# A Mamba-style mixer on one core: the projection weights' high and low parts move to the odd quarters

## What was changed

In the loops over quarters of ScalarE and of GpSimd, `split_tile` (the making of `w_hi`, and of `w_lo`) leaves the head of the even quarters. It now stands in the odd quarters: on ScalarE behind the first tap or the tanh of that quarter, on GpSimd at the quarter's head. What was done at the head of quarter 2i + 2 is so done in quarter 2i + 1, in front of that quarter's `decay` on ScalarE and of `times_b_c` on GpSimd. Tile 1 of a group is made in the last quarter of the group before, and in the first group by the prologue.

```diff
@@ scalar: group
                     for t in range(QUARTERS):
-                        if t % 2 == 0 and (t > 0 or late) and not (ends and t == QUARTERS - 2):
-                            split_tile(g, t // 2 + 1)
                         if kind(t)[2] is None:
                             tanh_half(g, t)
                         else:
                             first_tap(g, t)
+                        if t % 2 == 1 and not (ends and t >= QUARTERS - 3):
+                            split_tile(g, t // 2 + 2)
                         if t and kind(t - 1)[2] is not None:
                             tanh_half(g, t - 1)
```

## The computation

```python
proj = einsum('bsd,ed->bse', xn, in_proj_w)        # z (gate), x, B, C and dt
hBC = silu(causal_conv4(proj_xBC) + conv_b)        # per channel, 4 taps
dt = clip(softplus(dt + dt_bias), 0, 100)
A_cum = cumsum(dt * A)                             # inside a chunk
L = exp(segsum(dt * A))                            # decays from token s to token l
Y = (C B^T * L) @ (x * dt) + carried_states + D * x
g = Y * silu(gate)
out = rmsnorm_per_group(g) * norm_w
return x + out @ out_proj_w.T + feed_forward(xn)
```

## The kernel as it stood

| what | value |
|---|---|
| runs | 1593.64, 1592.47, 1593.52 us; median 1593.52 us |
| profiled execution | 1595.16 us, span 1593.4 us |
| granted TensorE clock, mean | 0.998 |
| PE busy | 1565.5 us (98%) |
| DVE busy | 1320.1 us (83%) |
| ACT busy | 1178.1 us (74%) |
| POOL busy | 1048.6 us (66%) |

### One profiled run, no edit

The page is one execution under the profiler, slowest core; times in us unless marked ns, Lnnn a source line. Parts: engine busy times, 40 slices in busy tenths (PEclk is TensorE's granted clock), DMA queues, the critical chain, the costliest instruction groups (busy, mean ns, idle before and its releaser), DMA issues.

```text
span 1593.4 us, 24887 instructions
## 1 busy us (share of the span) xinstructions
PE 1565.5 (98%) x8188; PEld 1234.9 (77%) x8188; DVE 1320.1 (83%) x1826; ACT 1178.1 (74%) x2880; POOL 1048.6 (66%) x674
## 2 busy tenths in 40 slices
PE   6999999999999999999999999999999999999998
PEld 5877777787777877787777877787777877787776
DVE  7972778898988898888988898888988798888986
ACT  5522698868887688858887688858887788858885
POOL 0500378866877577866886577857876677856776
PEclk9999999999999999999999999999999999999999
DMA  7000334332333433422333333333343334323331
GB/s 286 2 26 34 104 120 133 120 87 92 120 120 107 123 109 121 125 92 80 121 123 113 114 118 120 122 90 99 120 128 106 112 111 127 116 91 102 120 111 66
DMA packets 112256, 172.45 MB, mean 108 GB/s; under 512 B 10400, under 2 KB 44192, under 8 KB 112128
## 3 DMA queue, kind: packets, MB, share of 16 engines
q1 hardware_dynamic: 112128, 170.87, 34.2%
HBM read 150.64 MB, written 20.19 MB: 107 GB/s over the span
## 4 chain that ended last, share of the span: by engine, by line
PE 68%; DVE 7%; ACT 5%; DMA 4%; POOL 3%; issue 2%; SPq 1%; ACTq 0%; DVEq 0%
PE ps L961 38%; PE ps L1024 6%; PE ps L1022 6%; PE ps L1023 6%; PE ps L977 5%; DMA parked<-x_blocks 3%; PE ps L981 2%; DMA c_row<-decays 2%; PE ps L995 2%; DVE wo_lo L1353 2%; DVE cv L1261 1%; ACT dec L1164 1%; DVE xdt L1325 1%; PE ps L1005 1%; POOL dec L1509 1%
## 5 line engine op out<-in xcount | busy, mean ns | idle before, releaser
L1509 POOL TENSOR_TENSOR dec<-dec,cb 128x768 f32<-128x768 f32 x256 | 488.0, 1906 | 222.4 <-ACT dec L1174 221.0
L1261 DVE SCALAR_TENSOR_TENSOR cv<-ps,par,cv 128x510 f32<-128x510 f32 (+2 forms) x456 | 339.5, 745 | 119.8 <-ACT cv L1148 109.1
L961 PE MATMUL ps<-xn_hi,w_hi 128*128 128x512 f32 x1152 | 323.6, 402 | 4.7 <-POOL w_lo L1499 3.6
L1164 ACT ACTIVATE dec<-c_row,tok_g 128x128 f32<-128x128 f32 x1024 | 325.3, 392 | 0.9 <-issue 0.9
L961 PE MATMUL ps<-xn_lo,w_hi 128*128 128x512 f32 x1152 | 316.7, 397 | 0.0
L961 PE MATMUL ps<-xn_hi,w_lo 128*128 128x512 f32 x1152 | 316.1, 396 | 0.0
L961 PEld LDWEIGHTS ps<-xn_hi,w_lo 128*128 128x128 f32 x1152 | 217.2, 189 | 52.7
L961 PEld LDWEIGHTS ps<-xn_lo,w_hi 128*128 128x128 f32 x1152 | 216.5, 188 | 52.9
L961 PEld LDWEIGHTS ps<-xn_hi,w_hi 128*128 128x128 f32 x1152 | 209.1, 188 | 49.7 <-POOL w_lo L1499 6.3
L1499 POOL TENSOR_TENSOR w_lo<-w_raw,w_hi 128x512 fp32r<-128x512 f32 x142 | 187.4, 1320 | 39.8 <-ACT w_hi L1121 39.8
L1518 POOL TENSOR_TENSOR g_lo<-zs,g_hi 128x512 fp32r<-128x512 f32 x94 | 142.9, 1520 | 104.6 <-ACT g_hi L1185 104.6
(11 more groups left out here) (160 smaller groups left out, 2511.1 us busy)
## 6 DMA issues: line engine op xcount, KB each, us to landing
c_row<-decays SPq DMA_DIRECT2D x128, 512.0 KB, 4.3
w_raw<-w_in SPq DMA_DIRECT2D x145, 260.0 KB, 3.5
wo_raw<-w_out SPq DMA_DIRECT2D x32, 513.0 KB, 3.7
parked<-x_blocks SPq DMA_DIRECT2D x62, 256.0 KB, 3.4
x_rows<-parked SPq DMA_DIRECT2D x248, 64.0 KB, 2.0
raw_g<-w_gate SPq DMA_DIRECT2D x4, 688.0 KB, 10.8
raw_u<-w_up SPq DMA_DIRECT2D x4, 688.0 KB, 15.1
raw_d<-w_down SPq DMA_DIRECT2D x3, 768.0 KB, 18.4
```

Source lines behind the costliest of these rows:

```text
L961: mm = pe.matmul(ps[:, t % 3, :], w[:, tile % 2, k, :], v[:, k, n * HT:(n + 1) * HT], start=(w is w_hi and v is xn_hi and k == 0), stop=(w ...
L1164: down = act.activation(dec[:, d, 2 * b + e, 2 * z, :], c_row[:, u % 2, e, c:c + P], ACT.Relu, bias=c_g[:, t, h:h + 1], scale=-1.0)
L1261: tap = dve.scalar_tensor_tensor(out=cur, in0=taps_view(ps[:, t % 3, :], 0, S - d), scalar=par[:, tile, 3 - d:4 - d], in1=cur, op0=ALU.mul ...
L1509: pool.tensor_tensor(v, v, cb[:, 2 * n + b, :, :].rearrange("p c l -> p (c l)") .unsqueeze(1).to_broadcast([P, 2, 3 * P]), ALU.mult).then_ ...
```

## Expected

The prediction took TensorE to bound the kernel where the change acts. Its terms, 3.6 - 0.7 - 0.9 = 2.0 us gained, gave a forecast of 1591.5 us, range 1588.5 to 1595.5 us.

## On the chip

Run time went up by 3.4%.

| | before | after |
|---|---|---|
| median | 1593.40 us (1592.47 to 1593.64, 4 runs) | 1646.92 us (1646.10 to 1648.08, 4 runs) |
| ratio after / before | | 1.034, 95% interval 1.0328 to 1.0352 |
| span of the profiled execution | 1593.4 us | 1645.6 us |
| PE busy | 1565.5 us | 1579.3 us |
| DVE busy | 1320.1 us | 1392.6 us |

The account below looks back on a forecast made before the run.

Parts of the forecast that it names:

- TensorE bounds the kernel, and its 3.6 us of waits for `w_lo` go: TensorE, busy 1297.15 of 1300.00 us from 240 us on, no longer waits for w_lo: at most 3.6 us gained.
- ScalarE's price: Odd quarters on ScalarE: the w_hi copy (0.62 us) ahead of the decays makes each decay's second half up to 0.6 us later.
- GpSimd's price: Odd quarters on GpSimd: with the w_lo product (1.29 us) moved ahead, work after each decay's second half comes up to 1.3 us later.
- 0.7 us given back for late decay products: While the first group fills, one more copy precedes the decay product TensorE once awaited for 1.2 us: about 0.7 us lost.
- 0.9 us given back for the sum of squares and its like: A 1.29 us product precedes the sum-of-squares chain; GpSimd's 0.92 us wait before g_lo absorbs most: 0.9 us lost over all groups.
- The strongest way to the other side: y and sum of squares wait about 0.6 us at two places per group, eight groups: some 1603 us; slower by >0.2%: 0.12.

## Looking back

### Why the prediction was wrong

The prediction was 1591.5 us, at most 1595.5; measured were 1646.92 us. The main cause: on GpSimd the subtraction that makes `w_lo`, the low part of the projection's weights, from ScalarE's high part `w_hi` was put in front of the first of the two decay products of the odd quarter. With only that one order mended, `w_lo` between the two products and all else as changed, the kernel took 1593.80 us. The decay products and VectorE's `xdt` are the two operands of the y matmuls, for which TensorE had hardly waited before.

- **TensorE bounds the kernel, and its 3.6 us of waits for `w_lo` go.** That held for the kernel before, and the waits went. They won nothing that can be seen: with `w_lo` between the two products they were gone as well, and the time was that of before (ratio 0.9998 to 1.0017). In the changed kernel TensorE was idle for 38.8 of 1350 us in its long stretch.
- **ScalarE's price: the second half of the decays comes up to 0.6 us later.** The runs show no cost of that. With ScalarE's copy moved alone, and `w_lo` on GpSimd where it had been, the kernel took 1591.26 us, 0.1% less than before (ratio 0.9978 to 0.9998).
- **GpSimd's price: what follows the second half of each decay comes up to 1.3 us later.** This is the step that failed. It counted the 1.3 us of `w_lo` and overlooked the wait that `w_lo` brings with it. GpSimd goes through its instructions in the order of the program, and `w_lo` waits for `w_hi`, which ScalarE now makes only behind the first tap or tanh of the odd quarter. The first product, whose decays were made in the quarter before and which used to fill that gap, stands behind it. At one pair of y products that was read in both traces, the first product had begun 0.14 us after its decays; now it began 2.33 us after them, of which 1.08 us was GpSimd still waiting for `w_hi` and 1.25 us `w_lo`. The second product then came straight behind the first, and ended 3.59 us after its own decays and not 2.16. Over the span GpSimd's waits in front of the products fell from 221.0 to 17.2 us, and those in front of `w_lo` rose from 39.8 to 219.0 us.
- **0.7 us given back for late decay products.** The forecast took it from a single wait of 1.2 us in the whole trace for ample room. A wait of zero says nothing of the slack: at the same pair before the change, `xdt` was ready 1.13 us ahead of the y matmuls and the second product 1.69 us (929.09 - 927.40). Both came 1.43 us later there after the change, which is more than the room of `xdt`. Over the span TensorE's waits for the products came to 14.5 us, and for `xdt` to 24.4 us.
- **VectorE.** The prediction had no term for it. With the two products back to back in the odd quarter, VectorE's instructions of that quarter that read two SBUF tensors ran against them. Its busy time rose by 72.5 us, of which 51.3 us were the additions of a finished group, which stand just ahead of `xdt`. With the additions cut to 8 of 512 columns the changed order cost 34.9 us (1618.07 against 1583.14), with the additions whole 53.5 us: by this some 19 us hang on their length, and in the run with the cut TensorE still waited 19.7 us for late products. With the additions whole but a quarter later, the changed order cost 22.4 us (1658.80 against 1636.39), by which 31 us would hang on them; but that move made TensorE wait for other things. How the loss divides between products that come late and a VectorE that is held up stays open.
- **0.9 us given back for the sum of squares and its like.** No wait of TensorE for it shows.
- **TensorE's clock.** Also without a term: the granted clock fell from 0.998 to 0.990 in the mean. The busy time of the same matmuls rose by 13.8 us; 1.0% of 1645.6 us less 0.2% of 1593.4 us is 13.3 us. The rise sits in the y matmuls, right behind the waits: L977 went from 158.4 to 169.1 us and L981 from 100.1 to 106.6 us, and the large matmul groups of the projections and of the output did not grow. So about a quarter of the loss is matmuls that ran slower, and the granted clock accounts for it.
- **The strongest way to the other side**, y and the sum of squares waiting 0.6 us at two places in each of eight groups for 1603 us, named y and the moved product rightly, but not the size: TensorE waited for y's operands in 33 places and for 1.2 us in the mean, and the clock came on top. It had neither the wait for `w_hi` nor the collision with VectorE.

The Trainium skill, "SBUF — State Buffer", section "Who interferes with whom", says that a VectorE instruction with two SBUF inputs contends with a GpSimd instruction that reads SBUF, and that the order of issue decides which of the two blocks. The traces agree on the contention: cut to 8 columns, an addition takes 1887 ns in the median in the changed kernel, beside the products, and 216 ns in the kernel before, mostly away from them, while VectorE's sums that read one operand from PSUM stayed at 673 ns (674 before). No run here isolates the order of issue.

### What to carry to other kernels

Before an instruction is moved up in an engine's order, ask what it waits for, and which ready work then stands behind that wait: the price is the wait and the instruction's length together. At the pair of y products that was read, the ready product stood still for 1.08 us of waiting and for 1.25 us of the instruction itself. A consumer that never waits may still have only a microsecond of room, so measure from the producer's end to the consumer's start. And look at what other engines do in the stretch into which work is pushed together: here VectorE's additions went from 1155 to 2068 ns in the mean beside GpSimd's products.

### What the runs showed of the hardware

Right behind a wait of TensorE of 2.43 us in the changed kernel, the stretch from 794.7 to 799 us had a granted clock of 0.61, and the next was back at full. Of the two levels, 1.2 and 2.4 GHz, 0.61 is a mixture, mostly of the lower one. A wait of 2.42 us two groups earlier, which ended at 427.0 us, was followed by a clock of 1.00 (stretch, us; busy PE, PEld, DVE, ACT, POOL; granted clock; DMA share, GB/s):

```profile
427.00:431.30 4.30, 4.29 (x41) 3.37 (x42) 4.16 (x7) 4.30 (x13) 4.25 (x4) 1.00 0.33 111
...
794.70:799.00 4.30, 4.23 (x32) 2.97 (x32) 4.17 (x7) 4.30 (x12) 4.24 (x4) 0.61 0.35 116
799.00:812.00 13.00, 13.00 (x62) 10.50 (x59) 11.83 (x16) 10.27 (x27) 9.91 (x7) 1.00 0.18 66
```

Of the seven waits of 2.40 to 2.44 us, one in each of seven groups, the last five were followed by a granted clock of 0.60 or 0.61 over 4.3 us and the first two by 1.00. So waits of one length had either outcome, and what decides between them is not shown.

The second surprise is that a VectorE instruction's length hardly mattered while it ran beside GpSimd's products: 8 columns took 1.9 us, 512 columns 2.3 us in the median. And cutting the additions to 8 columns made the kernel before faster by 10.4 us (1583.14 us against 1593.50), though TensorE showed no wait there for what stands behind them: its idle time fell by 4.4 us and its busy time by 7.7 us, and from 1540 us on its granted clock was 0.99, where it had been 0.93. What links the cut to these was not traced.
